# Second layer of a two-layer model: 16 features by 8 states per scan group, and part of the stack transfers on ScalarE's queue

## The diff under test

A group becomes 16 features by 8 states: NH = N // 2 = 8 states, DH2 = 128 // NH = 16 features. Each row of the time step is then copied to 8 partitions and not to 16, and one copy of 1 MB serves eight groups, four for each half h of the states. The first half writes its decays to another place, the second half writes them in place. B and C are held for both halves (512 KB each a batch, before 256 KB), and their columns are interleaved. Two of the three parts of the stack are transferred from ScalarE's queue, four issues for each part and half of the features. The hidden product is written over the Silu result, so a gate waits for the down matmuls of the unit before. Expert weights get five slots of one expert each, in place of three slots of two, and rows and sums of the experts move in pieces of two rows.

```diff
-    order = [(s, j, i) for s in range(ST) for i in range(4) for j in range(4)]
+    order = [(s, j, i, h) for s in range(ST) for i in range(2) for h in range(2) for j in range(4)]
+
+    def decay_of(b, k):
+
+        j, h, n = order[k][1], order[k][3], 4 * (b - 1) + k // 8
+        if h:
+            return steps_of[n % 3][:, bass.ts(j, T)]
+        if b == 1:
+            return hs[:, k % NA]
+        return first_half[n >= QS][:, bass.ts(j, T)]
...
         def decay(b, k):
-            s, j, i = order[k]
-            g = 16 * s + 4 * j + i
-            n = 8 * (b - 1) + k // 4
+            s, j, i, h = order[k]
+            g = 16 * s + 4 * j + 2 * i + h
+            n = 4 * (b - 1) + k // 8
             if b == 1 and k == 0:
                 act.wait_ge(begin["negated"], 1)
-            if k % 4 == 0:
-                act.wait_ge(decays_in[quad(n)].sem, decays_in[quad(n)].at(use(n)))
-            decay_of = home(n)[:, bass.ts(j, T)]
-            nc.scalar.activation(decay_of, decay_of, ACT.Exp, scale=a_neg[:, g:g + 1]).then_inc(da_done.sem, 1)
+            if k % 8 == 0:
+                act.wait_ge(steps_in[n % 3].sem, steps_in[n % 3].at(n // 3 + 1))
...
+                if b > 1:
+                    act.wait_ge(scanned.sem, scanned.at(b, k - 4) if k else scanned.at(b - 1, GROUPS - 4))
+            nc.scalar.activation(decay_of(b, k), steps_of[n % 3][:, bass.ts(j, T)], ACT.Exp, scale=a_neg[:, g:g + 1]).then_inc(da_done.sem, 1)
+
+        def stack(b, s, i):
...
+            act.wait_ge(made.sem, made.at(b, s + 1))
+            hold(act)
+            for c in range(4):
+                act.dma_start(block_in[32 * i:32 * i + 32, (2 * b + s) % NB, c], part[32 * c:32 * c + 32, s, i]).then_inc(stacked[s].sem, 16)
...
             act.wait_ge(g_full.sem, g_full.at(v))
-            act.wait_ge(half_done.sem, half_done.at(v - 1))
+            act.wait_ge(down_done.sem, down_done.at(v - 1))
             n = size(j)
...
+                if k in (20, 24):
+                    stack(b + 1, (k - 20) // 4, 0)
+                if k in (22, 26):
+                    stack(b + 1, (k - 22) // 4, 1)
 
         def main(tail):
             act.wait_ge(before["x1"].sem, before["x1"].at(B))
+            for k in range(AHEAD):
+                decay(1, k)
             schedule(batch, tail)
```

SyncE's side:

```diff
+        def load_steps(b, m):
+            n = 4 * (b - 1) + m
+            s, i = divmod(m, 2)
+            if n >= 3:
+                c, last = divmod(n - 3, 4)
+                sp.wait_ge(scanned.sem, scanned.at(c + 1, 8 * last + 8))
                 hold(sp)
...
-            rows = dt_d[b % 2, s, 8 * i:8 * i + 8].unsqueeze(1).to_broadcast([8, N, 4 * T])
-            sp.dma_start(home(n), rows).then_inc(decays_in[quad(n)].sem, 16)
+            rows = dt_d[b % 2, s, DH2 * i:DH2 * i + DH2].unsqueeze(1).to_broadcast([DH2, NH, 4 * T])
+            sp.dma_start(steps_of[n % 3], rows).then_inc(steps_in[n % 3].sem, 16)
...
-                if b == 1 and k in (4, 8, 12, 15, 18):
-                    load_decays(1, {4: 3, 8: 4, 12: 5, 15: 6, 18: 7}[k])
-                if 1 < b <= B and k % 4 == 2 and k < 20:
-                    load_decays(b, (k + 10) // 4)
+                for t in range(2):
+                    for j in pair_at(b, k, WEIGHTS[t]):
+                        load_weights(j, t)
+                if 1 < b <= B and k == 1:
+                    load_steps(b, 2)
+                if b <= B and k == 9:
+                    load_steps(b, 3)
...
-                if nxt and k % 4 == 2 and k > 20:
-                    load_decays(b + 1, (k - 22) // 4)
+                if nxt and k in (22, 26):
+                    load_steps(b + 1, (k - 22) // 4)
...
-                    if k in (21, 22, 23):
-                        stack(b + 1, 0, k - 21)
-                    if k in (25, 26, 27):
-                        stack(b + 1, 1, k - 25)
+                    if k in (23, 27):
+                        stack(b + 1, (k - 23) // 4, 2)
```

More of the change, by code:

```diff
@@ L34 @@
 GROUPS = DI * N // 128
+NH = N // 2
+DH2 = 128 // NH
 CONV = 4
@@ L73, in constants @@
     ident = np.eye(128, dtype=np.float32)
-    spread = np.zeros((3, 32, 4, 128), np.float32)
-    for i in range(4):
+    spread = np.zeros((3, 32, 2, 128), np.float32)
+    for i in range(2):
         for p in range(128):
-            spread[:, i * 8 + p // N, i, p] = 1
-    gather = np.zeros((128, 4, 32), np.float32)
-    for i in range(4):
+            spread[:, i * DH2 + p // NH, i, p] = 1
+    gather = np.zeros((128, 2, 32), np.float32)
+    for i in range(2):
         for p in range(128):
-            gather[p, i, i * 8 + p // N] = 1
+            gather[p, i, i * DH2 + p // NH] = 1
     part = np.arange(128)
@@ L104, in constants @@
         "c_ident": ident,
-        "c_spread": spread.reshape(96, 4, 128),
+        "c_spread": spread.reshape(96, 2, 128),
         "c_gather": gather,
@@ L715, in main @@
                     copy_latent(b + 2)
-            for k in range(layer1["ahead"]):
-                layer1["decay"](1, k)
         def tail(k):
@@ L1315, in layer1 @@
     NA = 12
-    NR = 3
+    NR = 5
     NX = 3
@@ L1319, in layer1 @@
     NB = 3
-    Q4 = 6
-    QS = 30
+    QS = 15
     AHEAD = 3
@@ L1340, in layer1 @@
     by_row = slots[:].rearrange("p r c -> p (r c)")
[L1341 to L1353, removed]
+    steps_of = [early("steps0", [128, 4 * T])[:], early("steps1", [128, 4 * T])[:], by_row[:, 0:4 * T]]
     spread, a_neg, ht, wtap, ur = (first[n] for n in ("spread", "a_neg", "ht", "wtap", "ur"))
-    sz, b_rep, c_rep = ([early(f"{n}0", [128, *shape]), None] for n, shape in (("sz", [ST, T]), ("b_rep", [T]), ("c_rep", [T])))
+    sz, b_rep, c_rep = ([early(f"{n}0", [128, *shape]), None] for n, shape in (("sz", [ST, T]), ("b_rep", [2, T]), ("c_rep", [2, T])))
     xr = sb("y_xr", [128, B, TT, D])
-    decays[3] = xr[:, B // 2:].rearrange("p b t d -> p (b t d)")
+    first_half = [xr[:, B // 2:].rearrange("p b t d -> p (b t d)"), by_row[:, 4 * T:8 * T]]
     yt = sb("yt", [128, ST, T])
-    wm = sb("wm", [128, NR, 2, 3 * FF1])
+    wm = sb("wm", [128, NR, 3 * FF1])
     xg = sb("xg", [128, NX, 4, D + 1])
@@ L1396, in layer1 @@
     dt_out = [count(f"dt_out{i}", 1, 16) for i in range(ST)]
-    decays_in = [count(f"decays_in{i}", 1, 16) for i in range(4)]
+    steps_in = [count(f"steps_in{i}", 1, 16) for i in range(3)]
     du_full = count("du_full", GROUPS)
@@ L1413, in layer1 @@
     down_done = count("down_done", 1)
-    wm_in = [count(f"wm_in{i}", 2, 16) for i in range(NR)]
+    wm_in = [count(f"wm_in{i}", 1, 16) for i in range(NR)]
     xg_in = [count(f"xg_in{i}", 1, 16) for i in range(NX)]
@@ L1455, in pair_at, with use @@
         return [pair] if pair < 2 * NPAIR else []
+    def use(pair, t):
+        return sum((2 * q + r) % NR == (2 * pair + t) % NR for q in range(pair + 1) for r in range(size(q)) if 2 * q + r <= 2 * pair + t)
     def turned(pair):
@@ L1510, in load_rows, with load_weights @@
             n = size(j)
-            sp.dma_start(xg[:, j % NX, 0:2 * n], moe["rows"][grp][512 * i:512 * i + 256 * n].rearrange("(s p) c -> p s c", p=128))\
+            sp.dma_start(xg[:, j % NX, 0:2 * n].rearrange("p (t s) c -> p t (s c)", s=2),
+                         moe["rows"][grp][512 * i:512 * i + 256 * n].rearrange("(t p s) c -> p t (s c)", p=128, s=2))\
                 .then_inc(xg_in[j % NX].sem, 16)
-        def load_weights(j):
+        def load_weights(j, t):
             grp, i = divmod(j, NPAIR)
-            r = j % NR
-            if j >= NR:
-                sp.wait_ge(down_done.sem, down_done.at(pair_unit[j - NR]))
+            if t == size(j):
+                return
+            r = (2 * j + t) % NR
+            before_it = j - 2 if t else j - 3
+            if before_it >= 0:
+                sp.wait_ge(down_done.sem, down_done.at(pair_unit[before_it]))
                 hold(sp)
[L1520 to L1523, removed]
+            expert = sp.value_load(tile_expert[0:1, grp, 2 * i + t:2 * i + t + 1], min_val=0, max_val=E)
+            sp.dma_start(wm[:, r], io["wmoe"][bass.ds(expert, 1)].rearrange("o p c -> p (o c)")).then_inc(wm_in[r].sem, 16)
         def store_pair(j):
@@ L1549, in store_dt, with wait_steps @@
             if b > 2:
-                for q in range(4 * s, 4 * s + 4):
-                    wait_decays(b - 2, q)
+                for m in (2 * s, 2 * s + 1):
+                    wait_steps(b - 2, m)
             sp.dma_start(dt_d[b % 2, s].rearrange("r (j t) -> j r t", j=4), dtu[:, 0, s]).then_inc(dt_out[s].sem, 16)
-        def wait_decays(b, q):
-            n = 8 * (b - 1) + q
-            sp.wait_ge(decays_in[quad(n)].sem, decays_in[quad(n)].at(use(n)))
+        def wait_steps(b, m):
+            n = 4 * (b - 1) + m
+            sp.wait_ge(steps_in[n % 3].sem, steps_in[n % 3].at(n // 3 + 1))
             hold(sp)
[L1559 to L1564, removed]
+        def load_steps(b, m):
+            n = 4 * (b - 1) + m
+            s, i = divmod(m, 2)
+            if n >= 3:
```

(18 more changed lines are left out.)

97 lines of the change are left out of this document (55 added, 42 removed).

## What the kernel has to compute

```python
# L1 attention: DI = 256 features, N = 16 states, R = 64
xz = h @ in_proj_w; u, z = split(xz)
u = silu(causal_conv4(u) + conv_b)
xdbl = u @ x_proj_w                    # dt_r [64], Bm [16], Cm [16]
dt = softplus(dt_r @ dt_proj_w + dt_proj_b)
A = -exp(A_log)                        # [256, 16]
# for each time step t:
hst = exp(dt_t[..., None] * A) * hst + dt_t[..., None] * B_t[:, None, :] * u_t[..., None]
y_t = einsum('bdn,bn->bd', hst, C_t)
# after the scan:
out = ((y + u * D) * silu(z)) @ out_proj_w
# L1 ffn: sigmoid gate, the best 2 of 8 experts, one shared expert
shared = silu(xf @ Ws1) * (xf @ Ws3) @ Ws2
h = silu(xf @ We1[e]) * (xf @ We3[e])
routed = sum over the chosen e of w[e] * (h @ We2[e])
out = (shared + routed) / 3
```

## Where the time went without the edit

| | |
|---|---|
| Profiled execution, its time | 1194.0 us |
| Span of its profile | 1192.2 us |
| VectorE (DVE) busy | 929.6 us, 78% |
| TensorE (PE) busy | 862.9 us, 72% |
| GpSimd (POOL) busy | 606.3 us, 51% |
| ScalarE (ACT) busy | 523.8 us, 44% |
| Mean granted TensorE clock | 0.812 |
| First scan of the second layer starts | 467.7 us |
| Last scan starts | 1178.6 us |
| VectorE busy, 640 to 1040 us | 65 to 72 us of each 80 us |
| DMA engines, mean busy share, 640 to 1040 us | 0.64 to 0.77 |

### Profiler output for the unedited kernel

How to read it: one execution, slowest core, us unless ns; L and a number is a source line. 1 busy time by engine, 2 the same in 40 slices (tenths; PEclk the granted TensorE clock), 3 DMA queues, 4 the chain that set the end, 5 groups by cost and what they waited for, 6 DMA issues and landing times. The chain is left out here.

```text
span 1192.2 us, 12240 instructions
## 1 busy us (share of the span) xinstructions
PE 862.9 (72%) x3584; PEld 410.3 (34%) x3584; DVE 929.6 (78%) x1253; ACT 523.8 (44%) x760; POOL 606.3 (51%) x358
## 2 busy tenths in 40 slices
PE   3667978879887865784687787777787787754654
PEld 1113333333332322342345344344444444321111
DVE  3467886977868556997669869889879789689796
ACT  0022213123122523583566566767675665652330
POOL 1021121122111563477448836558878678469985
PEclk9569788788896978698789989889988889765655
DMA  4887747667370156667775775767866766556651
GB/s 131 207 186 154 191 137 159 170 179 172 84 163 30 47 159 141 164 168 173 185 198 182 201 197 174 198 193 200 225 191 160 198 192 171 174 134 134 144 136 32
DMA packets 101055, 191.75 MB, mean 161 GB/s; under 512 B 12379, under 2 KB 66332, under 8 KB 88572
## 3 DMA queue, kind: packets, MB, share of 16 engines
q1 hardware_dynamic: 89724, 182.54, 57.8%
q0 software_dynamic: 11264, 8.43, 4.2%
HBM read 146.54 MB, written 31.80 MB: 150 GB/s over the span
## 5 line engine op out<-in xcount | busy, mean ns | idle before, releaser
L1694 POOL TENSOR_TENSOR hs<-hs,c_rep 128x1024 f32<-128x1024 f32 x123 | 308.1, 2505 | 163.0 <-DVE hs L1937 162.5
L2044 PE MATMUL p_s_du<-block_in,spread 96*128 96x512 bf16 x256 | 114.5, 451 | 160.4 <-DVE hs L1937 159.9
L1928 DVE TENSOR_TENSOR p_s_du<-p_s_du,b_rep 128x512 f32<-128x512 f32 x256 | 174.5, 682 | 29.9 <-PE p_s_du L2044 29.7
L1937 DVE TENSOR_TENSOR_SCAN hs<-decays,p_s_du 128x512 f32<-128x512 f32 x132 | 161.2, 1221 | 13.9 <-DVE p_s_du L1928 0.5
L1937 DVE TENSOR_TENSOR_SCAN hs<-slots,p_s_du 128x512 f32<-128x512 f32 x100 | 122.1, 1221 | 10.3 <-DVE p_s_du L1928 0.5
L1832 ACT ACTIVATE decays<-decays,a_neg 128x512 f32<-128x512 f32 x132 | 92.0, 717 | 80.6 <-DMA decays<-dt_rows 75.6
L2044 PEld LDWEIGHTS p_s_du<-block_in,spread 96*128 96x128 bf16 x256 | 25.7, 102 | 282.9 <-DVE hs L1937 239.9
L804 DVE TENSOR_TENSOR value_prod<-p_eb_y_acc,v 128x512 f32<-128x512 f32 x128 | 83.9, 685 | 48.5 <-PE p_eb_y_acc L1111 47.9
L1728 POOL DMA_INDIRECT y_xr<-moe_sums,position x64 | 106.4, 1662 | 11.3 <-issue 8.4
L515 POOL TENSOR_TENSOR sc<-ex,ex_part 128x1024 f32<-128x1024 f32 x8 | 17.0, 2126 | 173.1 <-ACT ex_part L621 173.1
L2058 PE MATMUL p_eb_y_acc<-hs,gather 128*32 128x512 f32 x512 | 89.5, 779 | 6.9 <-POOL hs L1694 4.3
(11 more groups left out here) (191 smaller groups left out, 1700.9 us busy)
## 6 DMA issues: line engine op xcount, KB each, us to landing
decays<-dt_rows SPq DMA_DIRECT2D x33, 1024.0 KB
qb<-rq_rows SPq DMA_DIRECT2D x32, 1024.0 KB, 13.6
slots<-dt_rows SPq DMA_DIRECT2D x25, 1024.0 KB
wm<-in_wmoe SPq DMA_DIRECT2D x48, 384.0 KB, 9.8
moe_rows<-zeros SPq DMA_DIRECT2D x8, 774.0 KB, 6.6
stack<-ex_part SPq DMA_DIRECT2D x96, 64.0 KB
block_in<-y_part SPq DMA_DIRECT2D x192, 32.0 KB
y_xr<-dt_rows SPq DMA_DIRECT2D x6, 1024.0 KB
```

The lines of the kernel that those rows point to most:

```text
L1694: nc.gpsimd.tensor_tensor(hs[:, n:n + 2], hs[:, n:n + 2], c_rep[p][:].unsqueeze(1).to_broadcast([128, 2, T]), ALU.mult)\
L1928: nc.vector.tensor_tensor(p_du[:, k % 2], p_du[:, k % 2], b_rep[p][:], ALU.mult).then_inc(dbu_done.sem, 1)
L1937: nc.vector.tensor_tensor_scan(hs[:, n % NA], home(8 * (b - 1) + k // 4)[:, bass.ts(j, T)], p_du[:, k % 2], 0.0, ALU.mult, ALU.add).then_i ...
L2044: nc.tensor.matmul(p_du[:, k % 2], spread[:, i], block_in[:, (2 * b + s) % NB, j], start=True, stop=True).then_inc(du_full.sem, 1)
```

## Forecast, written ahead of the run

VectorE was taken to set the pace where the change acts, with its products and scans, each scan waiting for ScalarE's decay. 1206 - 62 (idle time saved) + 4 (additions) = 1148 us, range 1108 to 1186.

## Measured

The kernel now needs 2.9% less time.

The changed kernel takes 1161.55 us (median of ten runs, 1151.27 to 1173.66) against 1204.11 us, a ratio of 0.9708 with an interval of 0.9652 to 0.9764. Its profiled execution took 1160.4 us with a span of 1158.6 us. TensorE's mean granted clock was 0.839 (0.812 before). Some executions are slower at a lower granted clock, and the ratios leave them out, so a ratio is not the quotient of the two medians.

The account below looks back on a forecast made before the run.

Parts of the forecast that it names:

- 4 us given back: What the additions, such as ScalarE's new issues, the gate's wait and the later first decays, were to cost: about 4 us.
- The chain of lateness: A late time-step copy on in-order ScalarE delays gate, up matmul, then VectorE's hidden product; ScalarE loses 139.5 us to late copies.
- half the bytes: The change halves the time-step copies of 1024 KB, so ScalarE's waits for them should nearly all go.
- a lead of some 20 us: With three buffers, each time-step copy comes about ten groups ahead, some 20 us, so ScalarE's waits nearly all go.
- The weights: Weight loads in the same SyncE queue would no longer wait behind as many copies; no size given.
- About 75% of 83.3 us: Saving on VectorE's idle time ahead of the hidden product (53.4 us) and injection product (29.9 us): 62 us less.
- The gate's wait for the down matmuls: On ScalarE a gate now waits for the preceding down matmuls, a delay of perhaps 2 us that partly shows.
- 16 issues a batch on ScalarE: Transfer issues added to ScalarE, at 362 ns each 5.8 us a batch, covered by the freed 139.5 us.
- the way to the other side: In-order ScalarE becomes the bottleneck, VectorE's gaps stay, time ends near 1240 us; slower by over 2% had chance 0.04.

## Review

### Why the prediction was right in direction and too large in its main term

The forecast was 1148 us, from 62 us of idle time saved and 4 us given back; the measured time is 1161.55 us against 1204.11 us, a gain of 42.6 us. The main cause of the gain is that ScalarE no longer waits for late copies of the time step: 153.1 us of waits before, none after, and the second layer, from its first scan to its last, went from 710.9 to 675.9 us. With its copies read from 16 rows of DRAM in place of 8 (each row stored twice), so that they land sooner, and nothing else of the change, the kernel before took 1152.22 us and its layer 671.9 us. With the copies of the changed kernel issued only four groups ahead, ScalarE waited 203.8 us again and the layer took 797.4 us, though that order also held up other transfers. TensorE's mean granted clock in the layer moved along, 0.81 before, 0.85 after, 0.84 with the sooner copies alone; no run holds it still, so how much of the gain came by way of the clock is open.

**The chain of lateness: right.** The prediction said that a late copy holds ScalarE, then the Silu in line behind it, the up matmul, and last VectorE. The trace before shows it link by link: a copy issued at 660.90 us and in hand at 678.39, the Silu at 680.43, the first up matmul at 681.50, and VectorE idle for 5.89 us until 689.20. But 7.04 us of ScalarE's wait became 1.56 us of TensorE's, and of the 5.89 us some 2.5 us are there without a late copy too. The Trainium skill, page DMA: Bandwidth & Descriptors, section Rules for kernel authors, advises issuing a transfer early and waiting for it late; the run with the late issue agrees.

**Why the waits went: half right.** It gave two reasons, half the bytes and a lead of some 20 us. Half the bytes are enough alone: the kernel before with half of each copy took 1150.14 us (672.5 us from first to last scan). They aren't needed either: the changed kernel with every copy transferred twice stayed at 675.9 us. It missed a third reason: with 16 features by 8 states, a copy is read from 16 rows of DRAM and not from 8. Giving the kernel before just that, all bytes and the old schedule kept, brought ScalarE's waits from 153.1 to 39.3 us and the time to 1152.22 us. Taking it from the changed kernel alone lost nothing (675.8 us), though a copy then landed in 14.7 us in the median and not in 7.8; a lead of some 20 us covered both. The lead with neither the fewer bytes nor the 16 rows was not run, so it is not shown that it is enough alone.

**The weights: sooner, but not what counted.** It said that weight loads would no longer wait behind as many copies. They landed in 4.1 us and not 9.8 us. But with copies read from 8 rows the changed kernel's weights took 10.8 us, and its layer stayed at 675.8 us.

**"About 75% of 83.3 us": the step that failed.** The sum booked three quarters of VectorE's idle time ahead of the hidden product of the experts and the injection product (dt * u times B) to ScalarE's lateness. It fell from 83.3 to 52.4 us, by 30.9 us and not 62. Even the kernel before with timely copies (16 rows) kept 32.5 + 12.3 = 44.8 us, so about 38.5 us of the 83.3 us was lateness, 46%, which is what its layer gained (39.0 us). About half of the 44.8 us is one wait a batch for the shared unit's second up matmul, which was 36.0 us before and stayed at 21 to 25 us in every kernel with timely copies. With the four x_proj matmuls moved behind it in TensorE's order, it fell to 15.1 us and the layer to 663.6 us. What holds the rest was not tested; in the trace the sum over the states and the output projection still stand between the unit's two up matmuls, some 2.2 us a batch. A wait on VectorE whose releaser is TensorE had been booked to ScalarE without looking at what TensorE did just before it.

**The gate's wait for the down matmuls: right that it partly shows.** ScalarE waits 78.1 us there, in 24 places. With the hidden product in tiles of its own the layer took 671.2 us, so what shows on balance is 4.7 us: 15.4 us of idle time on VectorE, less 10.7 us by which its other work, the subtractions named below above all, ran shorter.

**16 issues a batch on ScalarE: harmless, but mis-sized.** One was priced at 362 ns from a weight load; on ScalarE's queue the median was 613 ns, 9.8 us a batch. With all of them on SyncE again the layer took 681.4 us in the one profile, not less. ScalarE has the time once the waits are gone, which is why the way to the other side, an in-order ScalarE that becomes the bottleneck, did not come about. (Its price, 5.8 us over seven batches on top of 1206 us, makes 1247 us and not 1240.)

**Luck in the sum.** Two subtractions that cut the stack into bf16 parts got 7.6 us of new waits on VectorE and ran 11.5 us shorter; neither was in the forecast. Both come with the gate's wait, for without it the subtractions waited for nothing and ran 46.6 us again, as before. The 4 us that the sum gave back for all additions is what came out, 675.9 against 671.9 us with the sooner copies alone, but only through this balance.

### What to carry to other kernels

A copy that is late by a few us on an in-order engine also makes the unrelated work behind it late; but the wait is not its price, for here 153.1 us of ScalarE's waits cost the layer some 39 us. Compare the time from issue to arrival with the lead before counting bytes. Look at the shape of the transfer first: here 16 rows in place of 8, at two extra stores of 256 KB a batch, gave the kernel before as much as the whole rearrangement. And before a wait is booked to a cause, look at what its releaser did in the us ahead of it: a wait that comes once a batch at the same place may be the order of work.

### What the runs showed of the hardware that was not expected

**Rows of a transfer.** A copy of 1 MB read from 8 rows spread to 16 partitions took 12.5 us in a quiet stretch with the DMA engines' share at 0.45 to 0.81 for most of it; from 16 rows spread to 8, it ran at 246 to 279 GB/s in its middle with the share at 1.0 to 1.1. At the same place of the changed kernel a copy landed in 7.0 us with 16 rows and in 11.6 us with 8. The number of rows sets the pace of other transfers as well: weight loads landed in 4.1 us among 16-row copies, 6.1 us when these were doubled, and 10.8 us among 8-row copies with the bytes of the first case. The Trainium skill, page DMA: Bandwidth & Descriptors, section Rules for kernel authors, says that an outermost dimension under 16 confines a transfer to at most that many engines. The traces agree as far as they show it, which is not by engine: the share over the 8-row copy's way was 0.63 in the mean, with GpSimd's fetches in it, and such a copy has 9 semaphore updates and not 16.

**VectorE behind GpSimd.** The subtractions of 128x512 from two SBUF tiles take 0.68 us at the least and up to 3.26 us in the kernel before. Of its 28 in the second layer 25 began while a GpSimd product ran, and none of these took under 1.13 us; the other three took 0.68 us. The long one below began 0.25 us after a GpSimd product and ended 0.55 us after it; the short one began ahead of the product shown, in the last 0.33 us of another (start, duration):

```profile
813.31 2.93 POOL L1694 TENSOR_TENSOR hs<-hs,c_rep 128x1024 f32<-128x1024 f32 x1
813.56 3.23 DVE L1922 TENSOR_TENSOR y_part<-conv,y_part 128x512 bf16<-128x512 f32 x1
```

```profile
789.60 0.87 DVE L1945 TENSOR_TENSOR conv<-dtu,y_part 128x512 f32<-128x512 f32 x1 [0.76 <-ACT y_part L1816]
...
789.89 2.79 POOL L1693 TENSOR_TENSOR hs<-hs,c_rep 128x1024 f32<-128x1024 f32 x1
```

Here being a little later made an instruction shorter: the 28 took 46.1 us before and 34.6 us after. The Trainium skill, page SBUF — State Buffer, section SBUF: two separate sides, says that a VectorE operation with two SBUF inputs and a GpSimd operation that reads SBUF share one port pair, which whoever starts first holds to its end. These rows agree.
